# Expert stage of a language-model tower: half-row products in pairs, six banks for the hidden units, three sets of expert weights

**Profiler page.** One profiled execution on the slowest core, in us unless ns is written; L12 is line 12 of the kernel. 1 busy time (PEld: TensorE's weight loads), 2 busy tenths in 40 slices (PEclk: granted clock), 3 DMA queues, 4 the chain that ended last, 5 costly groups with the idle time before them and its releaser, 6 DMA issues.

```text
span 1286.4 us, 21299 instructions
## 1 busy us (share of the span) xinstructions
PE 1126.7 (88%) x7536; PEld 942.0 (73%) x7537; DVE 660.0 (51%) x2041; ACT 466.8 (36%) x865; POOL 291.4 (23%) x329
## 2 busy tenths in 40 slices
PE   5578899999999999999999989639899998999980
PEld 4467678778778777777877866428788887988870
DVE  2254676767767777677677775521122111122116
ACT  0233454453544444445345343203344232223320
POOL 2111023123213313213312220131212213112210
PEclk9688999999999999999999998859899999999995
DMA  9100000000000000000000000011311213112318
GB/s 307 34 7 7 1 7 20 1 20 20 10 11 20 13 8 19 19 2 20 19 1 14 14 7 7 13 54 54 111 37 45 81 37 114 40 37 68 94 35 294
DMA packets 35516, 55.36 MB, mean 43 GB/s; under 512 B 5394, under 2 KB 29412, under 8 KB 35444
## 3 DMA queue, kind: packets, MB, share of 16 engines
q0 software_dynamic: 11184, 28.32, 7.1%
q1 hardware_dynamic: 19908, 19.78, 5.3%
q10 hardware_dynamic: 4352, 6.29, 1.4%
HBM read 36.01 MB, written 18.37 MB: 42 GB/s over the span
## 4 chain that ended last, share of the span: by engine, by line
PE 73%; DVE 16%; DMA 4%; issue 4%; ACT 2%; SPq 1%; POOL 1%; DVEq 0%; POOLq 0%; ACTq 0%
PE heads L617 15%; PE ring L625 11%; PE ring L470 8%; PE ring L331 7%; PE ring L339 6%; PE heads L506 5%; DVE mb L1063 3%; PE heads L498 3%; PE ring L568 2%; PE ring L375 2%; PE ring L323 2%; PE ring L391 2%; PE ring L438 2%; PE ring L513 1%; PE ring L601 1%
## 5 line engine op out<-in xcount | busy, mean ns | idle before, releaser
L617 PE MATMUL heads<-xT,arena 96*128 96x256 f32 x888 | 231.7, 390 | 15.6 <-DMA arena<-in_e_b 8.2
L750 ACT ACTIVATE prob<-heads,arena 128x256 f32<-128x256 f32 x222 | 105.3, 474 | 258.0 <-PE heads L617 258.0
L617 PEld LDWEIGHTS heads<-xT,arena 96*128 96x128 f32 x888 | 165.1, 194 | 39.5 <-issue 16.2
L796 POOL TENSOR_TENSOR sm<-sm,const 128x2 f32<-128x2 f32 (+2 forms) x64 | 56.1, 877 | 534.2 <-DVE sm L930 335.4
L625 PE MATMUL ring<-arena,prob 128*128 128x192 f32 x888 | 177.0, 328 | 0.0
L625 PEld LDWEIGHTS ring<-arena,prob 128*128 128x128 f32 x888 | 151.9, 191 | 10.0
L1149 DVE COPY goes<-kq 128x4 f32<-128x4 f32 x38 | 6.5, 170 | 290.6 <-PE ring L601 290.6
L849 POOL DMA_INDIRECT expert_results<-y,goes_to x74 | 71.6, 968 | 269.4 <-DVE goes_to L1172 253.8
L1063 DVE TENSOR_REDUCE mb<-heads 128x4 f32<-128x1024 f32 x96 | 113.1, 1220 | 16.0 <-PE heads L498 16.0
L729 ACT ACTIVATE prob<-heads 128x1024 f32<-128x1024 f32 x96 | 93.0, 1021 | 38.6 <-PE heads L506 38.3
L470 PE MATMUL ring<-xT,w_qk 128*128 128x256 f32 x384 | 101.8, 419 | 1.1 <-ACT xT L657 1.1
(11 more groups left out here) (219 smaller groups left out, 1874.5 us busy)
## 6 DMA issues: line engine op xcount, KB each, us to landing
arena<-in_e_w POOLq DMA_DIRECT2D x18, 576.0 KB, 5.4
kq<-expert_rows SPq DMA_DIRECT2D x38, 194.0 KB, 2.5
early<-expert_results ACTq DMA_DIRECT2D x8, 384.0 KB, 6.3
kq<-expert_results ACTq DMA_DIRECT2D x8, 384.0 KB, 6.6
expert_rows<-idle SPq DMA_DIRECT2D x8, 194.0 KB, 9.3
expert_results<-y,goes_to POOLq DMA_INDIRECT x74, 2.3
expert_rows<-x,slots POOLq DMA_INDIRECT x64, 2.5
const<-in_const SPq DMA_DIRECT2D x1, 988.0 KB, 11.0
```

What stands on the lines that cost most here:

```text
L617: last = nc.tensor.matmul(heads[:, k % 4, 0:STEP], w[:, c, k * P:(k + 1) * P], eT[0:C, c, :], start=(c == 0), stop=(c == 1))
L750: nc.scalar.activation(eh[:, k, :], heads[:, k % 4, 0:STEP], ACT.Gelu, bias=e_b1[par][:, k:k + 1]).then_inc(h_ready, 1)
```

**Timings so far.**

| what | value |
|---|---|
| median of 3 runs | 1290.03 us (1288.6 to 1291.12) |
| the profiled execution's own time, and its span | 1288.37 us, 1286.4 us |
| TensorE (PE) busy | 1126.7 us, 88% of the span |
| ScalarE (ACT) / VectorE (DVE) / GpSimd (POOL) busy | 466.8 / 660.0 / 291.4 us |
| window 880 to 1235 us (experts): PE busy, granted clock | 340.81 of 355.00 us, 0.99 |
| same window: DVE / ACT / POOL busy | 65.25 / 116.14 / 83.19 us |
| `up` products, whole span | 888 records, 231.7 us busy |
| `down` products, whole span | 888 records, 177.0 us busy |

**Task.**

```python
def _moe_mlp(xn, gate_w, w1, b1, w2, b2):   # xn 4096 x 192, w1 8 x 192 x 768, w2 8 x 768 x 192
    T = xn.shape[0]
    logits = xn @ gate_w
    top_logits, top_idx = jax.lax.top_k(logits, TOP_K)          # TOP_K = 2
    top_gates = jax.nn.softmax(top_logits, axis=-1)
    gates = jnp.zeros((T, EXPERTS), xn.dtype).at[jnp.arange(T)[:, None], top_idx].set(top_gates)
    h = jax.nn.gelu(jnp.einsum('td,edh->teh', xn, w1) + b1, approximate=False)
    y = jnp.einsum('teh,ehd->ted', h, w2) + b2
    return jnp.einsum('ted,te->td', y, gates)
...
x = x + _attention(_layer_norm(x, ln1_g, ln1_b), qkv_w, qkv_b, proj_w, proj_b)
xn = _layer_norm(x, ln2_g, ln2_b).reshape(B * N, C)
moe_out = _moe_mlp(xn, gate_w, w1, b1, w2, b2).reshape(B, N, C)
return x + moe_out
```

**Patch.** The 192 features are cut as 128 + 64 rows and not as 96 + 96. A step first makes six products of 128 rows, one into each of six banks (the four of `heads` and banks 1 and 3 of `ring`), then six products of 64 rows that add to them: even blocks use rows 0 to 63, odd blocks rows 64 to 127, so `eT` holds the last 64 features twice, and the first layer's weights of two neighbouring blocks lie over each other. The doubling is a copy by ScalarE of 64 columns of the loaded rows ahead of the transposes. `turn` stands between the first layer and the second, and the second layer goes tile by tile, both tiles in bank 0 of `ring`. The two columns that say where a row goes stand ahead of the features. There are three sets of expert weights with a semaphore each: SyncE loads sets 0 and 1 early in the program, and ScalarE issues the load for expert e + 2 when it enters expert e. The loops over experts are written out, eight bodies per engine; the loops over steps stay.

```diff
-        e_sizes = (2 * H, HC * D, HC, D)
+
+
+        e_sizes = (H + H // 2, HC * D, HC, D)
...
-        ex = kq[0][:].rearrange("p j r n -> p (j r n)")[:, 0:NT * ROW].rearrange("p (t w) -> p t w", w=ROW)
+        ex = kq[0][:].rearrange("p j r n -> p (j r n)")[:, 0:NT * (ROW + R)].rearrange("p (t w) -> p t w", w=ROW + R)
         eT, ey = xT[0], y[0]
+        e_w1.append(kq[1][:].rearrange("p j r n -> p (j r n)")[:, 0:e_sizes[0]])
+        for at, x in ((0, e_w2), (1, e_b1), (2, e_b2)):
+            x.append(early[1][:, sum(e_sizes[1:1 + at]):sum(e_sizes[1:2 + at])])
...
-            with eng.Fori(0, NE // 2) as pair:
-                for par in range(2):
-                    e = pair * 2 + par
-                    count = eng.value_load(steps_of[0:1, bass.ds(e, 1)], min_val=1, max_val=B * S // STEP)
-                    before = eng.value_load(steps_of[0:1, bass.ds(e + NE, 1)], min_val=0, max_val=MAX_STEPS - 1)
-                    if first is not None:
-                        first(par, e, before)
-                    with eng.Fori(0, count) as t:
-                        body(par, e, t, before + t)
+            for e in range(NE):
+                count = eng.value_load(steps_of[0:1, e:e + 1], min_val=1, max_val=B * S // STEP)
+                before = eng.value_load(steps_of[0:1, e + NE:e + NE + 1], min_val=0, max_val=MAX_STEPS - 1)
+                if first is not None:
+                    first(e, before)
+                with eng.Fori(0, count) as t:
+                    body(e, t, before + t)
...
+        def hidden(k):
+
+            return (heads[:, k, 0:STEP] if k < 4 else ring[:, 2 * k - 7, 0:STEP])
...
+        def load_expert(eng, e):
+            for to, name in ((e_b1[e % 3], "e_b1"), (e_b2[e % 3], "e_b2"), (e_w1[e % 3], "e_w1"), (e_w2[e % 3], "e_w2")):
+                eng.dma_start(to, A[name][e]).then_inc(e_loaded[e % 3], 16)
...
+            sp.wait_ge(fold_cp, len(factors))
+            load_expert(sp, 0)
+            load_expert(sp, 1)
...
-                for c in range(2):
-                    for t in range(NT):
-                        last = nc.tensor.transpose(ring[0:C, 2, c * S + t * P:c * S + (t + 1) * P],
-                                                   ex[:, t, c * C:(c + 1) * C], ident)
+                for t in range(NT):
+                    nc.tensor.transpose(ring[:, 2, t * P:(t + 1) * P], ex[:, t, AT:AT + P], ident)
+                for t in range(NT):
+                    last = nc.tensor.transpose(ring[:, 2, S + t * P:S + (t + 1) * P], ex[:, t, AT + P:AT + P + 2 * R], ident)
                 last.then_inc(x_turned, 1)
...
+            def weights(e, g):
+                pe.wait_ge(e_loaded[e % 3], e // 3 * 64 + 64)
                 pe.sem_inc(pe_passed, 1)
...
-                def up(k):
-                    w = e_w1[par][0:C, :].rearrange("p (c n) -> p c n", c=2)
-                    for c in range(2):
-                        last = nc.tensor.matmul(heads[:, k % 4, 0:STEP], w[:, c, k * P:(k + 1) * P], eT[0:C, c, :],
-                                                start=(c == 0), stop=(c == 1))
-                    last.then_inc(h_psum, 1)
-
-                def down(k):
-                    pe.wait_ge(h_ready, g * HC + (k + 1))
-                    w = e_w2[par].rearrange("p (c n) -> p c n", c=HC)
-                    for t_ in range(NT):
-                        last = nc.tensor.matmul(ring[:, t_, 0:D], eh[:, k, t_ * P:(t_ + 1) * P], w[:, k, :],
+            def step(e, t, g):
+                w1 = e_w1[e % 3]
+                w2 = e_w2[e % 3].rearrange("p (c n) -> p c n", c=HC)
+                pe.wait_ge(xT_ready, g + 2)
+                for k in range(HC):
+                    nc.tensor.matmul(hidden(k), w1[:, k * P:(k + 1) * P], eT[:, 0, :], start=True, stop=False)
+                for k in range(HC):
+                    half = slice(k % 2 * R, k % 2 * R + R)
+                    nc.tensor.matmul(hidden(k), w1[half, H + k // 2 * P:H + (k // 2 + 1) * P], eT[half, 1, :],
+                                     start=False, stop=True).then_inc(h_psum, 1)
+                pe.wait_ge(x_doubled, g + 2)
+                turn()
+                pe.wait_ge(y_ready, g + 1)
+                for t_ in range(NT):
+                    for k in range(HC):
+                        if t_ == 0:
+                            pe.wait_ge(h_ready, g * HC + (k + 1))
+                        last = nc.tensor.matmul(ring[:, 0, t_ * D:(t_ + 1) * D], eh[:, k, t_ * P:(t_ + 1) * P], w2[:, k, :],
                                                 start=(k == 0), stop=(k == HC - 1))
-                    return last
-
-                pe.wait_ge(xT_ready, g + 2)
-                up(0)
-                for k in range(1, HC):
-
-                    up(k)
-                    if k == 1:
-                        pe.wait_ge(y_ready, g + 1)
-                    if k == HC - 1:
-                        pe.wait_ge(x_loaded, g * 16 + 32)
-                        turn()
-                    down(k - 1)
-                down(HC - 1).then_inc(y_psum, 1)
+                last.then_inc(y_psum, 1)
...
+            def double(g):
+                act.wait_ge(x_loaded, g * 16 + 16)
+                nc.scalar.copy(ex[:, :, ROW:ROW + R], ex[:, :, AT + P:ROW]).then_inc(x_doubled, 1)
+
+
+            def weights(e, g):
+                if e + 2 < NE:
+                    act.wait_ge(y_ready, g + 1)
+                    load_expert(act, e + 2)
+                act.wait_ge(e_loaded[e % 3], e // 3 * 64 + 64)
+
+            def step(e, t, g):
+                double(g + 1)
                 for k in range(HC):
                     act.wait_ge(h_psum, g * HC + (k + 1))
-                    nc.scalar.activation(eh[:, k, :], heads[:, k % 4, 0:STEP], ACT.Gelu,
-                                         bias=e_b1[par][:, k:k + 1]).then_inc(h_ready, 1)
-
+                    nc.scalar.activation(eh[:, k, :], hidden(k), ACT.Gelu, bias=e_b1[e % 3][:, k:k + 1]).then_inc(h_ready, 1)
+
+            double(0)
...
-                nc.vector.tensor_copy(goes[:], ex[:, :, D:ROW])
+                nc.vector.tensor_copy(goes[:], ex[:, :, 0:AT])
                 for c in range(2):
-                    last = nc.vector.tensor_scalar(eT[0:C, c, :], ring[0:C, 2, c * S:(c + 1) * S], affine[:, c, 2:3],
-                                                   affine[:, c, 3:4], ALU.mult, ALU.add)
+                    last = nc.vector.tensor_scalar(eT[:, c, :], ring[:, 2, c * S:(c + 1) * S], e_affine[:, c, 0:1],
+                                                   e_affine[:, c, 1:2], ALU.mult, ALU.add)
                 last.then_inc(xT_ready, 1)
...
-                nc.vector.tensor_tensor(ey[:].rearrange("p (t d) -> p t d", d=D), ring[:, 0:2, 0:D],
-                                        e_b2[par].unsqueeze(1).to_broadcast([P, NT, D]), ALU.add)
+                nc.vector.tensor_tensor(ey[:].rearrange("p (t d) -> p t d", d=D), ring[:, 0, 0:NT * D].rearrange("p (t d) -> p t d", t=NT),
+                                        e_b2[e % 3].unsqueeze(1).to_broadcast([P, NT, D]), ALU.add)
...
-    a["e_w1"] = g[m + "w1"].reshape(NE, 2, C, H).transpose(0, 2, 1, 3).reshape(NE, C, 2 * H)
+    split = np.stack([g[m + "ln2_g"], g[m + "ln2_b"]], 1)
+    a["e_affine"] = np.stack([split[:P], np.concatenate([split[P:], split[P:]])], 1)
+    w1 = g[m + "w1"]
+    a["e_w1"] = np.concatenate([w1[:, :P], w1[:, P:].reshape(NE, R, HC // 2, 2, P).transpose(0, 3, 1, 2, 4).reshape(NE, P, H // 2)], 2)
```

More of the change, by code:

```diff
@@ L31 @@
 STEP = 256
+R = D - P
 REG = STEP + B * S
-ROW = D + 2
+AT = 2
+ROW = AT + D
 RESULTS = 2 * B * S
@@ L125, in block_kernel @@
         affine = sb("affine", [C, 2, 4])
+        e_affine = sb("e_affine", [P, 2, 2])
         base = sb("base", [P, B, NT * D])
@@ L195, in block_kernel @@
         ranked, idle_written = sem("counts_ready"), sem("idle_rows_written")
-        e_loaded = sem("expert_weights_loaded")
-        x_loaded, x_turned, xT_ready = sem("x_loaded"), sem("x_turned"), sem("xT_ready")
+        e_loaded = [sem(f"expert_weights_loaded_{k}") for k in range(3)]
+        x_loaded, x_doubled, x_turned, xT_ready = (sem(x) for x in ("x_loaded", "x_doubled", "x_turned", "xT_ready"))
         h_psum, h_ready, y_psum, y_ready = sem("h_psum"), sem("h_ready"), sem("y_psum"), sem("y_ready")
@@ L232, in beats @@
                 following[n] = next(at[n], None)
+        def hidden(k):
+            return (heads[:, k, 0:STEP] if k < 4 else ring[:, 2 * k - 7, 0:STEP])
         def by_tile(x, s):
-            return x2[s][:, :, 0:D] if x is x2 else x[s][:].rearrange("p (t d) -> p t d", d=D)
+            return x2[s][:, :, AT:ROW] if x is x2 else x[s][:].rearrange("p (t d) -> p t d", d=D)
         tower = [(0, t_wq, "t_wq"), (0, t_wk, "t_wk"), (1, t_wv, "t_wv"), (1, t_wo, "t_wo"), (1, bo_row[C:C + 1, :], "bo"),
@@ L241, in block_kernel @@
         rest = [(w_v2, "w_v2"), (w_pv, "w_pv"), (w_qk, "w_qk"), (w_v3, "w_v3"), (w_proj, "w_proj"), (w_gate, "w_gate"),
```

(88 more changed lines are left out.)

**Estimate beforehand.** The prediction took TensorE to bound the expert stage. From 1290 us it took off 44 us for 37 steps and 5 us for the changes of expert, giving 1241 us, range 1228 to 1262.

**Effect.** The kernel now needs 4.7% less time.

The changed kernel takes 1228.68 us (median of 4 runs, 1227.71 to 1229.76); the kernel before takes 1289.81 us beside it (1288.6 to 1291.12). The ratio is 0.9526, with a 95% interval of 0.951 to 0.9543: faster by 61 us. The profiled executions have spans of 1228.0 and 1286.4 us.

A forecast was written before the change was run, and what follows sets the result against it.

The forecast's parts named there:

- the larger term: Expert stage steps: net 1.2 us saved a step, 44 us over 37 steps, all on the path.
- the smaller: Between experts: 8.2 us of waits for weights vanish, some 3 us come back; 5 us in the sum.
- TensorE limits the expert stage: From 880 to 1235 us TensorE is busy for 340.81 of 355.00 us, and Gelu waits for it.
- The cut into 128 + 64 rows takes 1.1 us off a step: First layer: `up` falls from 5.2 to 4.1 us a step, 2.6 us for full-row products and 1.5 us for pairs.
- three times and not four: Attention: eight products in four row groups take 1.15 us, not 3.4 us, so the half-row pairs were put at 1.5 us.
- The row halves work side by side: First layer: neighbouring 64-row products in different row halves run together, taking 1.5 us rather than 2.6 us one after another.
- The new order of a step gains 0.1 us net: Each step: `spread` no longer ending just when TensorE wants `eT` gains 0.2 us; `down`'s first tile ends perhaps 0.1 us later.
- At the changes of expert 8 us of waits for weights go and 3 us come back: Between experts: 8.2 us of waits vanish; ScalarE's wait and four loads before its copy and Gelus may give back some 3 us.
- the cost I had feared: Changes of expert: ScalarE waits for the eviction and issues four loads before its copy and Gelus, some 3 us in all.
- Three sets of weights end the waits: Between experts: the 8.2 us of waits for weights should vanish with three sets.
- The strongest way to the slower side: Row halves don't overlap, steps stay near 9.7 us, ScalarE's lateness adds 1 to 2 us at eight changes: about 1300 us; slower 0.04.

**Why the prediction was right, and which term was mis-sized.**

The prediction was 1241 us in a range of 1228 to 1262; the measured time is 1228.68 us, faster as forecast and at the low end of the range. The main cause of the gain, 61 us by the medians, is TensorE's time for a step, which falls from 9.73 to 8.58 us over 37 steps, 42.5 us; the seven changes of expert no longer cost anything, another 19.5 us; about 3.5 us of that sum are lost at the two ends of the stage, which leaves the 58.4 us between the two profiled executions. The forecast had 44 us and 5 us for the two. The total came within the range, 0.7 us above its lower end, because the larger term was right; the smaller was a quarter of what it measured.

- **TensorE limits the expert stage, so its products count in full.** Right. It was busy for 340.81 of 355.00 us before and for 300.00 of 300.00 us after, at a granted clock of 1.00.
- **The cut into 128 + 64 rows takes 1.1 us off a step.** Right in kind, a little high: with everything of the change but this cut and its copy a step takes 9.52 us and the kernel 1265.98 us, with it 8.58 and 1228.68, so it is 0.94 us a step, 35 us over 37 steps (the medians differ by 37). The six half-row products take 1.49 us, as forecast at 1.5; the shortfall lies around them, in the six full-row products with 2.69 us for 2.6 and in the transposes behind. The reason was read wrongly. Eight products of 32 rows in the attention take 1.15 us in four row groups where eight one after another would take 3.4, and I took three times and not four for imperfect overlap. But the 1.15 us is a duration with the pipeline's latency in it, and the record starts show full overlap: four start within 0.02 us, and the fours follow at 0.32, 0.22 and 0.22 us, where a single product's records follow at 0.22. The pairs overlap as fully: with all six half-row products in one row half they take 2.79 us and side by side 1.49, a saving of 1.30 us, all that there is to be had from six products of 0.43 us. What is lost is a fixed 0.34 us a step for going from full-row products to half-row ones and back, and it is as large when nothing overlaps (a step of 9.86 us in one half, against 9.52 us with twelve full products). The Trainium skill, page "TensorEngine Tiling (Array Packing)", section "Key Properties", says that tiles work independently and that a change of the tiling mode drains TensorE; the trace agrees, with 1.30 us for the first, and for the second with a pause of 0.33 us in the weight loads at each of the two passages, which costs 0.34 us a step.
- **The row halves work side by side, rather than half-row products being cheap by themselves.** Right: with the same products in an order where neighbours share a half (blocks 0, 2, 4, then 1, 3, 5), the kernel takes 1247.82 us, and with all in one half 1276.62 us.
- **The new order of a step gains 0.1 us net.** It gained 0.20 us: with the order alone added, a step falls from 9.73 to 9.52 us. The first tile of the second layer (`down`) doesn't wait for late Gelus. That the whole step came out so close, 1.15 us saved for 1.2 forecast, is two misses that cancel, 0.16 us too much for the rows and 0.10 us too little for the order.
- **At the changes of expert 8 us of waits for weights go and 3 us come back, 5 us in all.** This is the step that failed. 19.5 us went. Only the 8.2 us of waits for weights had been counted. Two terms were left out. The two waits are followed by a granted clock of 0.50 in place of 1.00, for 6.8 and 3.4 us, and that costs the other 4.9 us of these two changes; and the five other changes, where the timeline has gaps of 1.05 to 1.44 us ahead of the first product, cost 6.4 us. Taken apart from the kernel before: writing out the loops takes the seven changes from 19.5 to 14.9 us, of which about 1.4 us are only a shorter stretch at the lower clock; with loads that come early and from ScalarE they cost 9.5 us, 0.8 us of each of five being ScalarE's late first Gelu, which is the cost I had feared; the new order of the step takes away all of the 9.5 us. What it changes is where the last wait of a step stands. With `up` and `down` in turns it stood ahead of the last two products, and the last Gelu ended 1.16 us before the step did; the gap says that leaving the loop and the register reads took longer than that. With the second layer tile by tile it stands ahead of the last seven, the last Gelu ends 3.7 us before the step does (2.9 us in the changed kernel), and the first Gelu starts more than 3 us into the step and not 1.2 us, so a late ScalarE no longer shows. That these distances are the reason is read from the timelines; no run moved them alone.
- **Three sets of weights end the waits.** The waits ended, but not by the third set: with two sets, each loaded by ScalarE as an expert is entered, the kernel takes 1227.95 us. The loads had been late because GpSimd issued them 6.4 us into the step, after its scatters had landed and it had left its loop, and that hurt at the two experts that have one step only. Issued by ScalarE 0.9 to 2.7 us into the step, they landed 0.9 and 1.1 us before they were needed.
- **The strongest way to the slower side**, halves that don't overlap and ScalarE late by 1 to 2 us at each change, gave 1300 us. It counted eight changes; there are seven, and at only five of them does ScalarE have loads to issue. Even with no overlap at all the kernel took 1276.62 us, since the order hides ScalarE's loads.

**What to carry to other kernels.**

Where TensorE is the limit and a product has rows to spare, put the remainder of two blocks into the two halves of the array (here they also write different banks; one bank was not tried), and gather all of them in one place, since each passage between full and partial rows costs a fixed amount (0.34 us for there and back). At a dynamic loop's boundary, look at how much queued work stands behind the engine's last wait: with seven products there and 3.7 us between the last Gelu and the step's end, loop exit, register reads and the next expert's loads all vanished from TensorE's time. Count a wait of TensorE with the lower clock behind it: 8.2 us of waits here cost 13.1 us. Before giving memory to another buffer, see when the load into the present one is issued, and by which engine.

**What was not expected of the hardware.**

Matmuls in different row halves can start out of the program's order: with blocks 0, 2 and 4 in the lower half written ahead of 1, 3 and 5 in the upper, block 1's product started before block 4's, and the six took 2.03 us where strict order in one half took 2.79. The Trainium skill, page "TensorE: Matmul & The Clock Gate", section "Step-by-step: what each phase is for", says that only weight loads are pulled ahead and that the matmuls themselves stay in program order; here the record starts show otherwise across row halves, and the measurement decides for the starts. The counts of finished blocks did come in the program's order: block 1's product was through at 1046.34 us, but its count came at 1046.72, after block 4's at 1046.67. So a Gelu that waits for the third count still found block 4 finished. Writing out a loop over pairs of experts was worth 0.3 us at a change inside a pair and 0.7 us at the jump back, counted at the five changes without a wait for weights; whether the register-addressed reads or the loop's own bookkeeping cost it, no run tells.
